# Graph attention with residual and layer norm: another split of the mask work, and a closing shared with ScalarE

**Trace summary.** One profiled execution on the slowest core, in us unless ns is written; L12 is line 12 of the kernel. 1 busy time (PEld: TensorE's weight loads), 2 busy tenths in 40 slices (PEclk: granted clock), 3 DMA queues, 4 the chain that ended last, 5 costly groups with the idle time before them and its releaser, 6 DMA issues.

```text
span 245.3 us, 10782 instructions; the slowest of 8 cores (242.8 to 245.3 us)
## 1 busy us (share of the span) xinstructions
PE 215.3 (88%) x4823; PEld 208.2 (85%) x4823; DVE 219.8 (90%) x373; ACT 205.2 (84%) x231; POOL 49.2 (20%) x93
## 2 busy tenths in 40 slices
PE   0699987999999999987999999999999999949800
PEld 0646977999999999987999999999999999949800
DVE  0679999999999999899999999999799999895980
ACT  2067999799999999999999999999999999980120
POOL 2003122122202221211211332213220000004350
PEclk9999999999999999999999999999999999988975
DMA  4995868778796876878888786877862300000020
GB/s 77 281 335 55 50 46 63 60 49 55 49 56 50 60 54 46 56 55 49 58 53 47 53 59 51 59 54 53 54 52 30 90 5 3 3 4 0 5 64 21
DMA packets 13262, 14.52 MB, mean 59 GB/s; under 512 B 1568, under 2 KB 12192, under 8 KB 13216
## 3 DMA queue, kind: packets, MB, share of 16 engines
q0 software_dynamic: 9216, 8.39, 51.6%
q1 hardware_dynamic: 3712, 5.44, 7.7%
q10 hardware_dynamic: 288, 0.00, 0.1%
HBM read 38.47 MB, written 0.52 MB: 159 GB/s over the span
## 4 chain that ended last, share of the span: by engine, by line
ACT 63%; DVE 12%; issue 10%; PE 8%; DMA 3%; POOL 0%; SPq 0%; POOLq 0%; DVEq 0%; ACTq 0%
ACT masks L448 55%; ACT feat L455 6%; PE ps L357 3%; DMA feat<-in_xT 3%; DVE masks L532 3%; DVE x_max L636 2%; PE ps L394 2%; DVE masks L581 1%; ACT hs L461 1%; PE ps L369 1%; PE ps L403 1%; DVE d_rows L688 1%; DVE stats L735 1%; PE ps L390 1%; DVE hs L719 1%
## 5 line engine op out<-in xcount | busy, mean ns | idle before, releaser
L448 ACT ACTIVATE masks<-d_rows,s_all 128x1024 fp8e4<-128x1024 f32 (+1 forms) x167 | 172.1, 1116 | 0.1
L394 PE MATMUL ps<-feat,masks 128*128 128x66 f16 x2560 | 165.9, 194 | 0.3 <-issue 0.2
L403 PE MATMUL ps<-feat,adj 128*128 128x132 f16 (+1 forms) x1024 | 138.1, 217 | 0.5 <-issue 0.5
L394 PEld LDWEIGHTS ps<-feat,masks 128*128 128x128 fp8e4 x2560 | 130.8, 98 | 0.6 <-issue 0.5
L390 PE MATMUL ps<-feat,masks 128*128 128x132 f16 x512 | 114.4, 223 | 7.1 <-DVE masks L581 5.8
L581 DVE TENSOR_TENSOR masks<-masks,adj 128x1024 uint32<-128x1024 uint32 (+1 forms) x66 | 78.2, 1185 | 6.1 <-ACT masks L448 4.9
L532 DVE TENSOR_SCALAR masks<-d_rows,s_all 128x1024 fp8e4<-128x1024 f32 (+1 forms) x97 | 68.0, 724 | 0.7 <-ACT d_rows L469 0.7
L294 POOL DMA_DIRECT2D adj<-in_adj x64 | 38.7, 605 | 141.7 <-DMA adj<-in_adj 115.1
L403 PEld LDWEIGHTS ps<-feat,adj 128*128 128x128 fp8e4 x1024 | 65.8, 97 | 0.6 <-issue 0.6
L400 PE MATMUL ps<-feat,masks 128*128 128x66 f16 x512 | 57.9, 194 | 0.0
L390 PEld LDWEIGHTS ps<-feat,masks 128*128 128x128 fp8e4 x512 | 50.1, 98 | 8.1 <-DVE masks L581 6.4
(11 more groups left out here) (69 smaller groups left out, 63.1 us busy)
## 6 DMA issues: line engine op xcount, KB each, us to landing
adj<-in_adj POOLq DMA_DIRECT2D x64, 128.0 KB, 4.9
feat<-in_xT SPq DMA_DIRECT2D x8, 512.0 KB, 11.0
xb<-in_x_own SPq DMA_DIRECT2D x1, 512.0 KB, 3.7
out_rows<-hs SPq DMA_DIRECT2D x4, 128.0 KB, 1.8
w_nat<-in_w_nat SPq DMA_DIRECT2D x1, 64.0 KB, 2.7
w_ext<-in_w_t SPq DMA_DIRECT2D x1, 64.0 KB, 3.7
bias_rows<-in_bias SPq DMA_DIRECT2D x1, 64.0 KB, 4.1
att<-in_att_src ACTq DMA_DIRECT2D x1, 0.5 KB, 3.1
```

The source lines that it names most:

```text
L394: pe.matmul(ps[:, t, (h - 1) * HALF:h * HALF], masks[:, slot, h, nodes], feat[:, jt, h, level * HALF:(level + 1) * HALF], start=False, sto ...
L403: mm = pe.matmul(ps[:, t, together:wide], adj8[:, jt % ADJ_RING, nodes], by_level[:, jt, level, 1, 0:own, :], start=False, stop=jt == NT - ...
L448: op = act.activation(masks[:, tile % RING, h, nodes], d_rows[:, h, nodes], ACT.Relu, bias=s_all[:, tile, h:h + 1], saturate=False)
```

**Timings so far.**

| what | us |
|---|---|
| median of 3 runs | 247.93 (247.35 to 248.3) |
| the profiled execution: its own time, and the span of its slowest core | 247.06, 245.3 |
| spans of the eight cores | 242.8 to 245.3 |
| VectorE, ScalarE, TensorE busy in 120:160 | 39.59, 40.00 and 39.84 of 40 |
| TensorE busy in 80:120 | 37.35 of 40 |
| TensorE busy in 216:219, and granted clock in 220:222 | 0 of 3, 0.50 |
| first matmul of a destination tile; last matmul | 39.3; 232.1 |
| VectorE done with the last mask | 221.6 |
| combining of the last part (line 688) begins on VectorE | 234.5 |
| last store leaves after the last normalising (line 745), which ends at | 240.4 |
| ScalarE, two activations of 128 x 32 (lines 475, 476): starts, time of each | 28.40 and 28.52, 0.27 |
| last 16 products of own tiles | 226.6 to 232.1 |

**Task.**

```python
def _L0_gnn_ref(x, adj_matrix, weight, att_src, att_dst, bias):
    n = x.shape[0]                                   # 8192; weight is (128, 128): 4 heads of 32
    heads = att_src.shape[1]
    f_out = weight.shape[0] // heads
    h_prime = (x @ weight.T).reshape(n, heads, f_out)
    alpha_src = jnp.sum(h_prime * att_src, axis=-1)
    alpha_dst = jnp.sum(h_prime * att_dst, axis=-1)
    C = alpha_src[None, :, :] + alpha_dst[:, None, :]
    adj_t = adj_matrix.T[..., None]
    tau = adj_t * jnp.exp(jnp.maximum(0.2 * C, C))
    tau_sum = jnp.sum(tau, axis=1, keepdims=True)
    att_weights = tau / tau_sum
    z = jnp.einsum('mnh,nhf->mhf', adj_t * att_weights, h_prime)
    return z.reshape(n, heads * f_out) + bias

x = _layernorm(x + _L0_gnn_ref(x, adj, weight, att_src, att_dst, bias), axis=-1)
```

**Modification.**

- In the steady part ScalarE makes the masks of 3, 2, 3, 2 heads in turn, in place of 3, 2, 3, 2, 3, 3, 2, 3; in the last ten source tiles 2, 3, 2, 2 in place of 2, 3. VectorE makes the remaining ones. Over the whole kernel 7 head masks go from ScalarE to VectorE.
- Six destination tiles are shared and two are own, in place of four and four, so the extra plane of the last head is 256 nodes wide in place of 512.
- The bias is loaded into `xb` first, and `x_own` is added to it by an accumulating DMA that GpSimd issues after the adjacency loads. GpSimd's addition of the two is gone.
- In the closing ScalarE takes the multiplication by the destinations' exponentials for parts 1, 2 and 3 (`times_own`) and the division's last multiplication for parts 0 and 1 (`rows_over_sums`), one activation for each tile and head.

```diff
--- before.py
+++ after.py
@@ -34,11 +34,13 @@
 HALVED = 2
 BY_NODES = 4
 PARTS = ((0, 2), (2, 4), (4, 6), (6, 8))
-FIRST_OWN_PART = 2
+TIMES_BY_SCALAR = (1, 2, 3)
+ROWS_BY_SCALAR = (0, 1)
+FIRST_OWN_PART = 3
 CUT = 2.0 ** -6
 EDGE_WORD = 0x38383838
 OWN_HEADS = 1
-SHARED_TILES = 4
+SHARED_TILES = 6
 GROUPS = ((0, 1), (1, 2), (2, 4), (4, 8))
 
 
@@ -51,9 +53,9 @@
 ACT_AT = {4: "h2", 5: "q e2", 6: "h3", 17: "e3"}
 DVE_AT = {4: "m2", 5: "x2 t2 r2", 6: "m3", 7: "x3", 8: "w2", 10: "v2", 15: "t3", 17: "r3", 19: "w3", 26: "v3"}
 ROW_HEADS = (3, 2, 1, 0)
-ACT_HEADS = (3, 2, 3, 2, 3, 3, 2, 3)
+ACT_HEADS = (3, 2, 3, 2)
 FIRST_HEADS = (2, 2, 2, 2, 2, 2, 3, 3)
-LAST_HEADS = (2, 3) * 5
+LAST_HEADS = (2, 3, 2, 2, 3, 2, 2, 3, 2, 2)
 
 
 def gat_resnorm(nc, xT, x_own, adj, w_nat_in, w_t_in, att_src, att_dst, bias, out):
...
...
@@ -231,7 +234,7 @@
 
         def closing_steps(k):
 
-            return 7 * k
+            return sum(6 if m in ROWS_BY_SCALAR else 7 for m in range(k))
 
         def part(k):
             return slice(*PARTS[k])
@@ -258,8 +261,7 @@
                 sp.dma_start(x_cols[:, c, :], xT[:, c * CHUNK * P:(c + 1) * CHUNK * P]).then_inc(x_in[c], 16)
 
             sp.wait_ge(masks_ready, OWN_AFTER)
-            sp.dma_start(xb[:, :, :], x_own.rearrange("(t p) k -> p t k", p=P)).then_inc(own_in, 16)
-            sp.dma_start(bias_rows[:, :], bias.rearrange("(a n) -> a n", a=1).to_broadcast([P, HF])).then_inc(own_in, 16)
+            sp.dma_start(xb[:, :, :], bias.rearrange("(a b n) -> a b n", a=1, b=1).to_broadcast([P, DT, HF])).then_inc(bias_in, 16)
             for k in range(NPART):
                 if k < NPART - 1:
                     sp.wait_ge(norm_by_scalar, k + 1)
@@ -294,14 +296,14 @@
                 gp.dma_start(adj8[:, i % ADJ_RING, :], adj[i * P:(i + 1) * P, :]).then_inc(adj_in[i % ADJ_RING], 16)
 
 
-            gp.wait_ge(masks_ready, STEPS)
-            gp.wait_ge(own_in, 32)
-            gp.tensor_tensor(xb[:, :, :], xb[:, :, :],
-                             bias_rows[:, :].rearrange("p (a n) -> p a n", a=1).to_broadcast([P, DT, HF]),
-                             ALU.add).then_inc(xb_ready, 1)
+            gp.wait_ge(bias_in, 16)
+            gp.dma_start(xb[:, :, :], x_own.rearrange("(t p) k -> p t k", p=P), accum_op=ALU.add).then_inc(own_in, 16)
 
             def residual(k):
-                gp.wait_ge(epi, closing_steps(k + 1))
+                if k in ROWS_BY_SCALAR:
+                    gp.wait_ge(rows_done, k + 1)
+                else:
+                    gp.wait_ge(epi, closing_steps(k + 1))
                 gp.tensor_tensor(y[:, part(k), :], y[:, part(k), :], xb[:, part(k), :], ALU.add).then_inc(residual_done, 1)
 
 
@@ -316,7 +318,7 @@
                     gp.wait_ge(rstd_step, 2 * k + 2)
                     gp.tensor_tensor(shift[:, part(k)], minus_mean[:, part(k)], rstd[:, part(k)], ALU.mult).then_inc(shift_ready, 1)
 
-            gp.wait_ge(xb_ready, 1)
+            gp.wait_ge(own_in, 16)
             residual(0)
             residual(1)
             power(0)
@@ -496,6 +498,27 @@
                     high(n)
 
 
+            def times_own(k):
+                act.wait_ge(sums_done, part(k).stop)
+                for t in range(part(k).start, part(k).stop):
+                    for h in range(1, OWN if k >= FIRST_OWN_PART else HEADS):
+                        op = act.activation(main[:, t, h, :], ps[:, t, (h - 1) * HALF:(h - 1) * HALF + V], ACT.Copy,
+                                            scale=q_own[:, t, h:h + 1])
+                op.then_inc(times_done, 1)
+
+            def rows_over_sums(k):
+                act.wait_ge(epi, closing_steps(k + 1))
+                for t in range(part(k).start, part(k).stop):
+                    for h in range(HEADS):
+                        op = act.activation(y[:, t, h * FO:(h + 1) * FO], main[:, t, h, 0:FO], ACT.Copy,
+                                            scale=inv_den[:, t, h:h + 1])
+                op.then_inc(rows_done, 1)
+
+            times_own(1)
+            rows_over_sums(0)
+            times_own(2)
+            rows_over_sums(1)
+            times_own(3)
             for k in range(NPART - 1):
                 act.wait_ge(shift_ready, k + 1)
                 for t in range(part(k).start, part(k).stop):
@@ -685,12 +708,15 @@
                 dve.wait_ge(sums_done, tiles.stop)
                 dve.wait_ge(q_ready, 1)
                 before = closing_steps(k)
+                if k in TIMES_BY_SCALAR:
+                    dve.wait_ge(times_done, TIMES_BY_SCALAR.index(k) + 1)
                 dve.tensor_reduce(level_sums[:, tiles, 0:blocks, :, :].rearrange("p t b q v -> p t (b q) v"),
                                   ps[:, tiles, first:first + blocks * SPAN].rearrange(
                                       "p t (c l v) -> p t c v l", c=2 * blocks, l=2), AX.X, ALU.add).then_inc(epi, 1)
-                dve.tensor_tensor(main[:, tiles, 1:own, :], by_head[:, :, :, 0, :],
-                                  q_own[:, tiles, 1:own].rearrange("p t (h o) -> p t h o", o=1)
-                                  .to_broadcast([P, n, own - 1, V]), ALU.mult)
+                if k not in TIMES_BY_SCALAR:
+                    dve.tensor_tensor(main[:, tiles, 1:own, :], by_head[:, :, :, 0, :],
+                                      q_own[:, tiles, 1:own].rearrange("p t (h o) -> p t h o", o=1)
+                                      .to_broadcast([P, n, own - 1, V]), ALU.mult)
                 dve.wait_ge(epi, before + 1)
                 dve.tensor_tensor(main[:, tiles, separate, :], level_sums[:, tiles, 0:blocks, 0, :],
                                   q_own[:, tiles, separate].rearrange("p t (h o) -> p t h o", o=1)
@@ -705,9 +731,9 @@
                 dve.tensor_tensor(main[:, tiles, 1:own, :], main[:, tiles, 1:own, :], by_head[:, :, :, 1, :], ALU.subtract)
                 dve.tensor_tensor(main[:, tiles, 0, :], main[:, tiles, 0, :], level_sums[:, tiles, 0, 1, :],
                                   ALU.subtract).then_inc(epi, 1)
-                divide(tiles, before + 4)
-
-            def divide(tiles, done):
+                divide(k, tiles, before + 4)
+
+            def divide(k, tiles, done):
                 n = tiles.stop - tiles.start
                 dve.wait_ge(epi, done)
                 dve.reciprocal(inv_den[:, tiles, :], main[:, tiles, :, FO]).then_inc(epi, 1)
@@ -715,6 +741,8 @@
                 dve.tensor_tensor(inv_den[:, tiles, :], inv_den[:, tiles, :],
                                   head_size[:, :].rearrange("p (a h) -> p a h", a=1).to_broadcast([P, n, HEADS]),
                                   ALU.mult).then_inc(epi, 1)
+                if k in ROWS_BY_SCALAR:
+                    return
                 dve.wait_ge(epi, done + 2)
                 dve.tensor_tensor(y[:, tiles, :].rearrange("p t (h f) -> p t h f", h=HEADS),
                                   main[:, tiles, :, 0:FO],
@@ -725,7 +753,7 @@
 
                 tiles = part(NPART - 1)
                 dve.wait_ge(epi, closing_steps(NPART))
-                dve.wait_ge(xb_ready, 1)
+                dve.wait_ge(own_in, 16)
                 dve.tensor_tensor(y[:, tiles, :], y[:, tiles, :], xb[:, tiles, :], ALU.add).then_inc(residual_done, 1)
 
             def moments(k):
```

More of the change, by code:

```diff
@@ L126, in gat_resnorm @@
         xb = sb("xb", [P, DT, HF])
-        bias_rows = sb("bias_rows", [P, HF])
         inv_den = sb("inv_den", [P, DT, HEADS])
@@ L197, in gat_resnorm @@
         sums_done = sem("sums_done")
+        times_done = sem("times_done")
+        rows_done = sem("rows_done")
         epi = sem("epi")
-        xb_ready = sem("xb_ready")
+        bias_in = sem("bias_in")
         residual_done = sem("residual_done")
```

**Effect.** Run time went up by 7.4%.

The changed kernel takes 266.7 us (median of four executions), beside 247.67 us for the kernel before: 1.074 of it, 95% interval 1.068 to 1.080. It was forecast to be faster. The profiled execution took 266.94 us, with a span of 265.2 us on its slowest core, core 1.

The account below looks back on a forecast made before the run. ScalarE set the pace up to the last mask, and TensorE would then be the tighter engine. TensorE's end 3.5 us earlier, less 1.2 us in the closing, gave -2.3 us: 245.6 us, 8 times in 10 between 243.2 and 248.6.

Parts of the forecast that it names:

- the loads and the removed addition of GpSimd lie off the path: Bias and `x_own` loads, GpSimd's dropped addition: claimed to lie off the path, with no time given for them.
- ScalarE's lighter share: Masks: ScalarE loses about 7.5 us; VectorE carries some 1 us more and can end them up to 4 us earlier.
- TensorE's end: Matmuls: shared tiles add about 3 us, waits shrink; end 3.5 us earlier, from 232.1 to 227.3 if all waits went.
- The closing: After TensorE's end: last part begins 3.5 us behind it instead of 2.4, 0.3 us shorter itself; 0.8 to 1.2 us back.
- The way in which it was to come out slower: Closing: new activations cost 0.485 us, step 0.4 us; 4 us added, 1.5 us gained ahead, 250.4 us; slower overall: 0.19.

**Why the prediction was wrong.**

**The main cause.** The change loads the bias by reading one 512 B row of HBM 1024 times, on each of the 8 cores, and while that load runs TensorE runs out of instructions. The load took 29.5 us, no 16 KB block of instructions arrived between 185 and 214 us, and TensorE, with nothing to wait for on any semaphore, stood still from 195.2 to 216.7 us. With the old load alone put back the changed kernel took 243.85 us in place of 266.46; with the new load alone put into the kernel before it took 265.67 in place of 247.24. With 1024 different rows read in the same transfer the changed kernel took 243.94. With half of the bias load, 512 reads of the row, it took 255.6 us, with stops of 4.4 to 9.2 us. Where TensorE stops says the same: behind exactly 8104 of its matmuls and weight loads on all eight cores, both in the changed kernel and in the kernel before with the new load, and with half of the load behind 8104 on seven cores and behind 7848, one block of 256 earlier, on the eighth.

**The step that failed: "the loads and the removed addition of GpSimd lie off the path".** The prediction put the load at nothing and gave no price for it. Its data is indeed not needed for more than 30 us after the issue (188.8 to 221.7 us in the kernel before). The data was off the path, but the DMA engines were not, for they carry TensorE's instructions: some 49 a microsecond, a block of 256 every 5 us. On the slowest core TensorE ran on for 9.3 us after the last block, 451 instructions, fewer than the 512 of two blocks, and then stopped. The price was 22.6 us (266.46 less 243.85). The stop on the slowest core was 21.5 us; behind it the granted clock was 0.50 until about 221.5 us, that is 1.2 GHz in place of 2.4. The Trainium skill (Runtime: NRT & Kernel Launch, section Instruction fetch mechanics) calls the cost of crossing such a block "mostly hidden". The kernel before agrees, with no wait of TensorE for "issue" above 0.6 us between 60 and 200 us; the changed one shows what happens when the DMA engines are held.

**What was readable ahead.** The kernel before loads 64 KB of bias in 4.1 us and 512 KB of `x_own` in 3.7 us: an eighth of the bytes, and longer. That was a reason to ask, but no price: the bias load was issued 0.4 us behind that of `x_own` on the same queue and landed 0.8 us behind it, so its 4.1 us are not those of 128 reads alone. No row of the kernel before gives the 29.5 us, and none gives the stop.

**ScalarE's lighter share: right.** Seven head masks moved to VectorE, and the halved extra plane cost 0.215 us in place of 0.283, as the forecast took it. VectorE's wait for ScalarE went from 4.9 to 1.1 us with the old load put back, and VectorE was done with the last mask at 216.4 us in place of 221.6, 5.2 us earlier, where the forecast had at most 4. Two products of the forecast are a little low (7 masks of 1.12 us are 7.8 us, not 7.5, and 64 times 0.07 us are 4.5 us, not 4.3); neither enters its sum.

**TensorE's end: the mechanism right, the size low.** The forecast had six shared tiles add about 3 us and the waits fall away, to 227.3 us if all went; it then held back 1.3 us for VectorE. With the old load put back TensorE's last matmul ended at 227.2 us, 4.9 us earlier than in the kernel before (232.1) in place of 3.5, and its wait for masks was nearly gone.

**The closing: right in direction, low in size.** The forecast gave back 0.8 to 1.2 us, because the last part waits for part 2's residual, behind part 1's, behind ScalarE's queue of small activations. Eight of those took 1.81 us in the changed kernel, a step of 0.22 us, near the 0.2 us assumed. Yet with the old load put back the last part began 4.2 us after TensorE's end, not 3.5, and was no shorter: 5.9 us from there to the end of the last normalising, as in the kernel before (234.5 to 240.4 us). With the old closing put in as well, in which VectorE alone multiplies and divides, the last part began 1.9 us after TensorE's end and the kernel took 241.95 us in place of 243.85: the closing costs 1.9 us.

**The sum of the other parts.** The forecast for the whole was 245.6 us. Everything but the load gave 243.85 us. TensorE's end came 1.4 us earlier than forecast and the closing cost 0.7 to 1.1 us more, which makes 244.9 to 245.3 us; the kernel before, from whose 247.93 us the sum was taken, took 247.24 us beside this run, 0.7 us less. About half a microsecond stays unexplained.

**The way in which it was to come out slower** was a closing 4 us longer, 250.4 us. That was not what happened; the loss was at a place that no term looked at.

**What to carry to other kernels.**

- A background load is not free because its data is needed late. Read its own time from issue to landing, and ask what else rides on the DMA engines meanwhile: here the instructions of an engine that issues 49 a microsecond and had 8 to 10.5 us of them in store when its last block came. An idle time that ends in "issue", with the packets of the instruction queue missing, is its sign.
- Do not broadcast a small row from HBM to many places by DMA while other work hangs on the DMA engines. Reading it 128 times took 4.1 us (behind another load), 512 times 14.3 us and 1024 times 29.5 us; cutting the load into eight pieces 3 us apart gave 265.99 us, no better than in one. Load it once for each partition and let an idle engine replicate it in its addition, as the kernel before did: its GpSimd took 2.35 us for that, off the path.
- When several edits come together, price each by itself: here one lost 22.6 us, one lost 1.9 us, and the rest brought the kernel from 247.24 to 241.95 us.

**What the runs showed that I had not expected.**

- Repeated reads of one row ran at about 38 packets of 512 B per us on a core (571 in 15 us) while all cores did the same, 19 GB/s with the DMA engines 5.9% busy. 1024 different rows of the same size landed in 4.1 us. In the kernel before with the new load, two of the eight cores had the same 1024 reads in 15.1 us and the others took 25.1 to 27.3, so the rate is not one fixed figure for a core. Whether the cores hinder each other there, or one alone would be as slow, was not tried.
- The slow reads delay other queues on the same core: adjacency loads of 128 KB took 13.3 us beside them in place of 4.9, and instruction blocks came 13 to 14 us apart in place of 5. The Trainium skill (DMA: Bandwidth & Descriptors, section Queues, rings and completion order) says that each DMA engine takes turns between the queues that have work, a packet at a time, and that such a packet holds typically 9 to 17 descriptors and at most 64. How the 1024 reads are grouped no run here shows; between 186 and 214 us of the changed kernel no instruction block got through. Behind its rows the bias load has 16 packets of 4 B that close it. In none of the 24 core traces of the changed kernel, the kernel before with the new load and the half load did the next block start ahead of the first of these: on core 2 of the changed kernel both came at 202.6 us, on core 1 at 214.3 and 213.3. That fits a block that stands behind the whole share of the load that one DMA engine has, but does not prove it; where inside the DMA engines or the HBM the block waits is left open.
- The accumulating load landed in 6.7 us for 512 KB and replaced GpSimd's addition of 2.35 us without changing the time: 243.94 us with both loads reading different rows, beside 243.85 us with the old load and the addition.
